# Top-1 experts and first MLP as unrolled, staggered loops; the given stage of the fast weights with products of 128 rows

### What is the reference?

```python
# B = 64 sequences, T = 92 tokens, D = 64
# 1. fast weights: what is given before the recurrence (H = 8 heads, DH = 32)
qkv = einsum('sbd,ed->sbe', layer_norm(x, g, b), slow_W)     # 64 -> 8 * (5 * 32 + 2) = 1296
q, k, v, rk, rv, beta, rbeta = split(qkv)
beta, rbeta = sigmoid(beta), sigmoid(rbeta)
q, k = sum_norm(elu(q) + 1), sum_norm(elu(k) + 1)
rk = softmax(rk)
# 2. first MLP (mixture of depths)
weights = x @ wr + br                       # one rating for each token
_, idx = top_k(weights, 46); sel = idx[:, :45]
y = gelu(x[sel] @ w1 + b1) @ w2 + b2        # 64 -> 256 -> 64
processed = zeros_like(x).at[sel].set(y * weights[sel])
out = processed + x
# 3. top-1 experts (E = 32 experts, 16 hidden units each)
idx = argmax(x @ router_w.T + router_b)
h = relu(einsum('nd,ndh->nh', x, W1[idx]) + b1[idx])
out = relu(einsum('nh,nhd->nd', h, W2[idx]) + b2[idx])
```

### What was edited?

In the given stage each sequence gets its own column block of `oT`, with zeros in the 64 rows of the other sequence, so that the products run over all 128 rows against the whole `w`; ScalarE copies the two halves with two instructions, and GpSimd clears `oT` once. In both other stages the loops are written out, the transposes read `xn` directly and the staging copy is gone, `xT` of the next group is made while this group is worked on, and credits given ahead of time are replaced by conditions on the group number. In the first MLP VectorE now adds the bias `b2` as it takes each output (the third product of each output is gone), the six ranking rounds lie between those takes, and the multiplication with `kept` and the two additions into `h` are done by group. In the top-1 experts the hidden products come in four chunks, each with its own semaphore step, with the next group's rating after the second chunk and the next group's transposes of the choice after the fourth.

```diff
@@ fw_given
-        oT = ctx.enter_context(nc.sbuf_tensor("fw_oT", [128, 2, T], F32))
+        oT = ctx.enter_context(nc.sbuf_tensor("fw_oT", [128, 2, 2, T], F32))
...
             nc.gpsimd.memset(zeros[:, :], 0.0).then_inc(zeroed, 1)
+            pool.wait_ge(zeroed, 1)
+            nc.gpsimd.memset(oT[:, :, :, :], 0.0).then_inc(zeroed, 1)
...
-                        ins = nc.tensor.matmul(ps[0:T, at:at + b - a], oT[u * D:(u + 1) * D, i % 2, :], w[u * D:(u + 1) * D, a:b], start=True, stop=True)
+                        ins = nc.tensor.matmul(ps[0:T, at:at + b - a], oT[:, i % 2, u, :], w[:, a:b], start=True, stop=True)
...
-                nc.scalar.activation(oT[:, i % 2, :], ps[0:128, TURN:TURN + T], ACT.Copy).then_inc(oT_ready, 1)
+                for u in range(2):
+                    own = slice(u * D, (u + 1) * D)
+                    ins = nc.scalar.activation(oT[own, i % 2, u, :], ps[own, TURN:TURN + T], ACT.Copy)
+                ins.then_inc(oT_ready, 1)
@@ depth_ffn
+X_BANK, H_BANK, Y_BANK, R_BANK = 0, 512, 1536, 3584
+NY = 4
+RANKS = range(0, KEPT, 8)
+WHEN = 9
 @block.gpsimd
 def _(pool):
...
+    nc.gpsimd.memset(xT[D:ROWS_PE, :, :], 0.0).then_inc(cleared, 1)
 @block.vector
 def _(dve):
     step = Chain(dve, steps)
...
+    def take(n):
+        dve.wait_ge(y_ready, n + 1)
+        at = Y_BANK + n % NY * 512
+        to = y[:, n * (G * D):(n + 1) * (G * D)].rearrange("p (b d) -> p b d", d=D)
+        nc.vector.tensor_tensor(to, ps[0:T, at:at + G * D].rearrange("p (b d) -> p b d", d=D), outer(b2[0:T, :], G), ALU.add).then_inc(y_read, 1)
+        dve.wait_ge(y_read, n + 1)
+    def finish(n):
+        own = slice(n * (G * D), (n + 1) * (G * D))
+        part = y[:, own].rearrange("p (b d) -> p b d", d=D)
+        nc.vector.tensor_tensor(m.h[:, own], m.h[:, own], m.xn[:, own], ALU.add)
+        step(nc.vector.tensor_tensor(part, part, inner(kept[:, n * G:(n + 1) * G], D), ALU.mult))
+        step(nc.vector.tensor_tensor(m.h[:, own], m.h[:, own], y[:, own], ALU.add))
     dve.wait_ge(weights, early.loaded)
     y3 = y[:, :].rearrange("p (b d) -> p b d", d=D)
     step(nc.vector.tensor_tensor(y3, m.xn[:, 0:F].rearrange("p (b d) -> p b d", d=D), outer(wr[:, :], B), ALU.mult))
     step(nc.vector.tensor_reduce(rating[:, :], y3, X, ALU.add))
     nc.vector.tensor_scalar(rated[:, :], rating[:, :], br[:, 0:1], None, ALU.add).then_inc(rating_ready, 1)
+    take(0)
     dve.wait_ge(rating_turned, 1)
...
+    step(nc.vector.tensor_copy(ratingT[:, :], ps[0:B, R_BANK:R_BANK + T]))
     step(nc.vector.tensor_copy(left[:, :], ratingT[:, :]))
...
+    for r, k in enumerate(RANKS):
         step(nc.vector.max(top[:, :], left[:, :]))
         if KEPT - k < 8:
             step(nc.vector.memset(top[:, KEPT - k:8], GONE))
         step(nc.vector.match_replace(left[:, :], top[:, :], left[:, :], GONE))
+        take(r + 1)
     nc.vector.scalar_tensor_tensor(keptT[:, :], left[:, :], GONE, ratingT[:, :], ALU.is_equal, ALU.mult).then_inc(kept_ready, 1)
+    for n in range(len(RANKS) + 1, WHEN):
+        take(n)
     dve.wait_ge(kept_turned, 1)
...
+    step(nc.vector.tensor_copy(kept[:, :], ps[0:T, R_BANK:R_BANK + B]))
+    for n in range(WHEN, NG):
+        take(n)
+        finish(n - WHEN)
+    for n in range(NG - WHEN, NG):
+        finish(n)
 @block.tensor
 def _(pe):
...
+    def turn_x(n):
+        if n >= 1:
+            pe.wait_ge(x_ready, n)
+        for q in range(G):
+            at = (n * G + q) * D
+            ins = nc.tensor.transpose(ps[0:D, X_BANK + q * T:X_BANK + (q + 1) * T], m.xn[:, at:at + D], m.ident[0:T, 0:T])
+        ins.then_inc(x_turned, 1)
+    def hidden(n):
+        pe.wait_ge(x_ready, n + 1)
+        if n >= 1:
+            pe.wait_ge(act_ready, n)
+        for k in range(2):
+            ins = nc.tensor.matmul(ps[:, H_BANK + 512 * k:H_BANK + 512 * k + GT], w1[:, k * 128:(k + 1) * 128], xT[:, n % 2, :], start=True, stop=True)
+        ins.then_inc(hidden_ready, 1)
+    def output(n):
+        pe.wait_ge(act_ready, n + 1)
+        if n >= NY:
+            pe.wait_ge(y_read, n - NY + 1)
+        for q in range(G):
+            at = Y_BANK + n % NY * 512 + q * D
+            for k in range(2):
+                ins = nc.tensor.matmul(ps[0:T, at:at + D], g[:, n % 2, k, q * T:(q + 1) * T], w2[:, k * D:(k + 1) * D], start=(k == 0), stop=(k == 1))
+        ins.then_inc(y_ready, 1)
     pe.wait_ge(weights, early.loaded)
...
+    pe.wait_ge(cleared, 1)
+    turn_x(0)
+    hidden(0)
+    for n in range(NG):
+        if n + 1 < NG:
+            turn_x(n + 1)
+        if n == 1:
+            pe.wait_ge(rating_ready, 1)
+            nc.tensor.transpose(ps[0:B, R_BANK:R_BANK + T], rated[:, :], m.ident[0:T, 0:T]).then_inc(rating_turned, 1)
+        if n == WHEN - 1:
+            pe.wait_ge(kept_ready, 1)
+            nc.tensor.transpose(ps[0:T, R_BANK:R_BANK + B], keptT[:, :], m.ident[0:B, 0:B]).then_inc(kept_turned, 1)
+        if n + 1 < NG:
+            hidden(n + 1)
+        output(n)
 @block.scalar
 def _(act):
...
+    def copy_x(n):
+        act.wait_ge(x_turned, n + 1)
+        if n >= 2:
+            act.wait_ge(hidden_ready, n - 1)
+        nc.scalar.activation(xT[0:D, n % 2, :], ps[0:D, X_BANK:X_BANK + GT], ACT.Copy).then_inc(x_ready, 1)
+    def gelu(n):
+        act.wait_ge(hidden_ready, n + 1)
+        if n >= 2:
+            act.wait_ge(y_ready, n - 1)
+        for k in range(2):
+            ins = nc.scalar.activation(g[:, n % 2, k, :], ps[:, H_BANK + 512 * k:H_BANK + 512 * k + GT], ACT.Gelu_apprx_tanh, bias=b1[:, k:k + 1])
+        ins.then_inc(act_ready, 1)
     act.wait_ge(weights, early.loaded)
...
+    act.wait_ge(cleared, 1)
+    copy_x(0)
+    for n in range(NG):
+        if n + 1 < NG:
+            copy_x(n + 1)
+        gelu(n)
 WIN = 8
@@ top1_experts
+X_BANK, R_BANK, C_BANK, H_BANK, O_BANK = 0, 512, 1024, 1536, 3584
 @block.gpsimd
 def _(pool):
...
+    nc.gpsimd.memset(xT[D:ROWS_PE, :, :], 0.0).then_inc(cleared, 1)
+    pool.wait_ge(cleared, 1)
+    nc.gpsimd.memset(xT[D:D + 1, :, :], 1.0).then_inc(cleared, 1)
+    pool.wait_ge(cleared, 2)
+    nc.gpsimd.memset(chosenT[:, :, :], 0.0).then_inc(cleared, 1)
+    pool.wait_ge(cleared, 3)
+    nc.gpsimd.memset(farT[:, :, :], 0.0).then_inc(cleared, 1)
 @block.tensor
 def _(pe):
+    def turn_x(n):
+        if n >= 1:
+            pe.wait_ge(x_ready, n)
+        for q in range(G):
+            at = (n * G + q) * D
+            ins = nc.tensor.transpose(ps[0:D, X_BANK + q * T:X_BANK + (q + 1) * T], m.xn[:, at:at + D], m.ident[0:T, 0:T])
+        ins.then_inc(x_turned, 1)
+    def rate(n):
+        pe.wait_ge(x_ready, n + 1)
+        if n >= 1:
+            pe.wait_ge(logits_read, n)
+        for q in range(G):
+            ins = nc.tensor.matmul(ps[0:T, R_BANK + q * E1:R_BANK + (q + 1) * E1], xT[:, n % 2, q * T:(q + 1) * T], wr[:, :], start=True, stop=True)
+        ins.then_inc(rated, 1)
+    def turn_chosen(n):
+        pe.wait_ge(chosen_ready, n + 1)
+        if n >= 1:
+            pe.wait_ge(far_ready, n)
+        for q in range(G):
+            ins = nc.tensor.transpose(ps[0:E1, C_BANK + q * T:C_BANK + (q + 1) * T], chosen[:, q, :], m.ident[0:T, 0:T])
+        ins.then_inc(chosen_turned, 1)
+    def hidden(n, k):
+        if n >= 1:
+            pe.wait_ge(relu_ready, (n - 1) * CH + k + 1)
+        at = H_BANK + 512 * k
+        nc.tensor.matmul(ps[:, at:at + GT], w1[:, k * 128:(k + 1) * 128], xT[:, n % 2, :], start=True, stop=False)
+        nc.tensor.matmul(ps[:, at:at + GT], spread[:, k * 128:(k + 1) * 128], farT[:, n % 2, :], start=False, stop=True).then_inc(hidden_ready, 1)
+    def output(n):
+        pe.wait_ge(relu_ready, (n + 1) * CH)
+        if n >= 1:
+            pe.wait_ge(added, n)
+        for q in range(G):
+            out = ps[0:T, O_BANK + q * D:O_BANK + (q + 1) * D]
+            for k in range(CH):
+                nc.tensor.matmul(out, hid[:, k, q * T:(q + 1) * T], w2[:, k * D:(k + 1) * D], start=(k == 0), stop=False)
+            ins = nc.tensor.matmul(out, chosenT[:, n % 2, q * T:(q + 1) * T], b2[:, :], start=False, stop=True)
+        ins.then_inc(out_ready, 1)
     pe.wait_ge(weights, early.loaded)
...
+    pe.wait_ge(cleared, 4)
+    turn_x(0)
+    rate(0)
+    turn_chosen(0)
+    for n in range(NG):
+        if n + 1 < NG:
+            turn_x(n + 1)
+        pe.wait_ge(far_ready, n + 1)
+        hidden(n, 0)
+        hidden(n, 1)
+        if n + 1 < NG:
+            rate(n + 1)
+        hidden(n, 2)
+        hidden(n, 3)
+        if n + 1 < NG:
+            turn_chosen(n + 1)
+        output(n)
 @block.scalar
 def _(act):
...
+    def copy_x(n):
+        act.wait_ge(x_turned, n + 1)
+        if n >= 2:
+            act.wait_ge(hidden_ready, (n - 1) * CH)
+        nc.scalar.activation(xT[0:D, n % 2, :], ps[0:D, X_BANK:X_BANK + GT], ACT.Copy).then_inc(x_ready, 1)
+    def relu(n, k):
+        act.wait_ge(hidden_ready, n * CH + k + 1)
+        if n >= 1 and k == 0:
+            act.wait_ge(out_ready, n)
```

(136 more changed lines are left out.)

4 lines of the change are left out of this document (removed).

### Where does the old version spend its time?

One profiled execution on the slowest core, in us unless ns is written; L12 is line 12 of the kernel. 1 busy time (PEld: TensorE's weight loads), 2 busy tenths in 40 slices (PEclk: granted clock), 3 DMA queues, 4 the chain that ended last, 5 costly groups with the idle time before them and its releaser, 6 DMA issues. The chain is left out here.

```text
span 8079.3 us, 205168 instructions
## 1 busy us (share of the span) xinstructions
PE 6033.6 (75%) x88426; PEld 4094.9 (51%) x88426; DVE 4768.1 (59%) x10343; ACT 2857.9 (35%) x5107; POOL 84.6 (1%) x162
## 2 busy tenths in 40 slices
PE   4977777775678875137676778888888888888798
PEld 3346665664678874125322335444444444444476
DVE  4862323224988872731587866666666666666643
ACT  2433332331000002001465335454454554554444
POOL 0000000000000000000000000000000000000000
PEclk9985555555788985656677989999999999999899
DMA  0221121111110000100000000000000000000000
GB/s 28 94 77 43 34 49 34 39 30 57 46 39 24 16 13 1 54 14 0 1 1 5 8 1 2 2 2 2 2 2 2 2 2 2 2 2 2 10 1 9
DMA packets 136044, 152.43 MB, mean 19 GB/s; under 512 B 30902, under 2 KB 116078, under 8 KB 135022
## 3 DMA queue, kind: packets, MB, share of 16 engines
q1 hardware_dynamic: 133791, 137.45, 6.2%
q10 hardware_dynamic: 1359, 1.95, 0.1%
HBM read 77.06 MB, written 62.50 MB: 17 GB/s over the span
## 5 line engine op out<-in xcount | busy, mean ns | idle before, releaser
L2628 PE MATMUL ps<-pal_onehot,pal_gram 128*92 128x465 f32 (+1 forms) x1536 | 781.4, 591 | 81.7 <-DVE pal_onehot L3040 81.4
L2796 ACT ACTIVATE pal_rext<-ps 92x465 f32<-92x465 f32 (+1 forms) x768 | 424.6, 553 | 704.6 <-PE ps L2628 704.6
L3040 DVE TENSOR_SCALAR pal_onehot<-ps,pal_key_sb 92x465 f32<-92x465 f32 (+1 forms) x768 | 520.8, 690 | 233.1 <-PE ps L2620 232.5
L2648 PE MATMUL ps<-pal_rel,pal_w_sb 128*128 128x450 f32 (+1 forms) x768 | 442.5, 661 | 185.7 <-DVE pal_rel L2988 185.7
L2638 PEld LDWEIGHTS ps<-pal_onehot,pal_rext 128*51 128x51 f32 x15872 | 440.0, 136 | 218.1 <-issue 93.5
L2638 PE MATMUL ps<-pal_onehot,pal_rext 128*51 128x45 f32 x15872 | 480.5, 226 | 53.0 <-ACT pal_rext L2796 37.4
L856 DVE TENSOR_TENSOR fs_share<-ps,fs_mask 128x384 f32<-128x384 f32 x64 | 30.1, 534 | 703.5 <-PE ps L645 703.5
L1068 PE MATMUL ps<-fr_terms,ident 123*123 123x192 f32 x2304 | 433.6, 352 | 0.0
L1072 PE MATMUL ps<-fr_terms,ident 123*123 123x192 f32 (+1 forms) x1560 | 332.9, 373 | 126.4 <-DVE fr_terms L1188 126.1
L1068 PEld LDWEIGHTS ps<-fr_terms,ident 123*123 123x123 f32 x2304 | 427.1, 206 | 0.0
L2806 ACT ACTIVATE pal_act<-ps,pal_b1s 128x450 f32<-128x450 f32 (+1 forms) x384 | 249.0, 648 | 468.2 <-PE ps L2648 466.0
(11 more groups left out here) (493 smaller groups left out, 12121.2 us busy)
## 6 DMA issues: line engine op xcount, KB each, us to landing
fw_fields<-fw_made SPq DMA_DIRECT2D x64, 460.0 KB
fs_xq<-fw_fields SPq DMA_DIRECT2D x32, 368.0 KB, 5.3
fr_z<-fw_z SPq DMA_DIRECT2D x32, 184.5 KB
fr_state<-fw_r SPq DMA_DIRECT2D x16, 369.0 KB
fs_xr<-fw_fields SPq DMA_DIRECT2D x32, 184.0 KB, 5.1
fs_xv<-fw_fields SPq DMA_DIRECT2D x32, 184.0 KB, 3.7
fs_xw<-fw_fields SPq DMA_DIRECT2D x32, 184.0 KB, 3.0
fw_r<-fs_r SPq DMA_DIRECT2D x64, 92.0 KB
```

Of the source, the lines that this page charges most:

```text
L2628: nc.tensor.matmul(ps[0:T, GATHER_AT[j % 2]:GATHER_AT[j % 2] + (u1 - u0) * KM], gram[:, :], onehot[:, h, u0 * KM:u1 * KM], start=True, sto ...
L2648: nc.tensor.matmul(ps[:, HIDDEN_AT[s % 2]:HIDDEN_AT[s % 2] + wide], w1[:, :], rel[:, s % 2, 0:wide], start=True, stop=True).then_inc(hidde ...
L2796: nc.scalar.activation(rext[0:T, h, u0:u1, 0:KM], ps[0:T, GATHER_AT[j % 2]:GATHER_AT[j % 2] + (u1 - u0) * KM].rearrange("t (s k) -> t s k" ...
L3040: nc.vector.tensor_scalar(onehot[0:T, h, u0 * KM:u1 * KM], ps[0:T, SPREAD_AT[j % 2]:SPREAD_AT[j % 2] + (u1 - u0) * KM], key[:, 0:1], None, ...
```

### How long did it take before?

| what | value |
|---|---|
| median of 3 runs | 8082.32 us (8081.27 to 8090.06) |
| profiled execution, its time and its span | 8081.05 us, 8079.3 us |
| TensorE matmul busy | 6033.6 us (75%) |
| VectorE, ScalarE, GpSimd busy | 4768.1, 2857.9, 84.6 us |
| given stage, first to last field product of VectorE | 183.8 to 507.1 us |
| first MLP, rating to the last addition | 3051.4 to 3233.2 us |
| top-1 experts, clearing of `farT` to the start of the last group's hidden activation | 3582.0 to 3907.0 us |

### Faster or slower?

Change in run time: -3.0%.

The changed kernel takes 7842.05 us as the median of three (7841.06 to 7845.29) against 8082.32 us. The ratio is 0.9701, with a 95% interval of 0.9679 to 0.9723: faster by 240 us.

The account below looks back on a forecast made before the run. The prediction took stores to bound the given stage, and serial work with waits and a low TensorE clock to hold both loops: 8082 - 4 (given stage) - 62 (first MLP) - 143 (top-1 experts) = 7873 us, range 7825 to 7945.

Parts of the forecast that it names:

- bound by its stores: Given stage: not bound by TensorE; VectorE waits 0.52 us for a store each sequence, so stores set a 5.04 us period.
- a gain of about 4 us: Given stage: products of 128 rows only make TensorE wait longer for the same stores; about 4 us out of 323.
- 6.5 us per group: First MLP: likeliest group time between 4.9 and 7.9 us; 104 us plus 16 against 182, giving 62 us.
- Both ends: First MLP: 3.0 us of work at full clock or 6.0 at 0.50, plus about 1.9 us wait: 4.9 to 7.9.
- The start and VectorE's tail: First MLP: 16 us added to the 104 us of the groups.
- some 9.7 us: First MLP before the change: 15 periods of this length from 3071.7 to 3219.0 us.
- 11.2 us per group: Top-1 experts: group time after the change, against 20.6 us; 180 us plus 12 against 335, giving 143 us.
- The product costs: Top-1 experts at full clock: hidden products two records in 0.62 us, 5.0 us; outputs 0.82 us per sequence, 3.3 us.
- The pause term: Top-1 experts: 1.4 us of remaining waits per group, with the next group's choice under the products.
- The rival: Both loops: clock stays 0.50, top-1 takes 22 us per group, VectorE's additions hold first MLP; 8100 us; slower by over 0.2%: 0.02.

### Why was the prediction right, and where its sizes were off?

**The cause.** Almost the whole gain of 240 us is in two loops: 159.0 us in the top-1 experts and 78.9 us in the first MLP. In both TensorE had been working group by group with pauses for other engines, at a granted clock of 0.67 in the top-1 experts and 0.50 in the first MLP. With the next group's transposes, rating and choice placed among this group's products, a top-1 group fell from 20.6 to 10.0 us: 4.9 us from TensorE's clock (busy 14.7 us at the granted clock 0.67 before, 9.8 us at 1.00 after, for the same products) and 5.7 us from pauses. Finishing each group before the next gave back 105.3 us of the 159.0. Making ScalarE wait for all four hidden chunks as well gave back another 40.3 us, and 13.4 us remain for all else, above all the written-out loop and the missing staging copy.

In the first MLP, finishing each group before the next gave back 36.4 us (30 to 40 us, as the overlapped stage differs between executions), with the granted clock at 0.50 throughout; 42.5 us are left for all else. By the traces of the kernel before and of that run they are three parts, which no run separates. TensorE's first transposes start 0.9 us behind the start of the rating instead of 14.7 us, because rating and ranking now lie beside its work: 13.8 us. A group costs 2.0 us less, 32 us in all: TensorE's busy time fell from 118.5 to 99.0 us with the bias products, and ScalarE's table loads of 1.28 us had lengthened the pause ahead of the hidden products from 0.64 to 1.92 us in every second group. VectorE's tail behind the last output is 3.5 us longer.

The Trainium skill, "TensorE: Matmul & The Clock Gate", Part 1, says that the default state of the clock is throttled and that activity releases it. The start of the overlapped top-1 loop agrees: the granted clock is 0.50 from 3503 to 3512 us, 0.77 in the next 10 us, in which TensorE is busy 9.75 us, and 1.00 from 3522 to 3630 us. In the group-by-group first MLP TensorE was busy 98.99 of 139.90 us, and the clock stayed at 0.50.

**The given stage was forecast to be bound by its stores, and was.** The prediction read from VectorE's waits that the stores set the period of 5.04 us, and still gave the stage a gain of about 4 us, for which no row speaks; it gained nothing. The period is 5.04 us after, too, and the stage took 321.9 us before, 322.1 us after, and 322.0 us with the 64-row products put back. TensorE's products of 512 columns fell from 237.5 to 172.7 us busy, and its idle time before them grew from 22.8 to 114.9 us, with the granted clock down from 1.00 to 0.82. With two of the five fields left out of each store the period fell to 4.56 us, so the stores do set the pace. That the period would then be TensorE's with 64 rows, as I held before that run, was wrong: it was 4.56 us with either shape, VectorE's own pace.

**The first MLP: right mechanism, mis-sized clock.** The prediction took 6.5 us per group, near the middle between full clock (4.9) and half clock (7.9), and so 62 us; measured are 5.3 us per group on average and 78.9 us. Both ends were nearly right: 4.63 us where the clock stays at 1.00, with a pause of 1.56 us (forecast 1.9) and work of 3.1 us (forecast 3.0), and 7.8 us with each group finished before the next and the clock at 0.50. The term that was off is the share of the two levels: the granted clock was 0.50 up to 3065 us, 0.70 up to 3078 us and 0.87 after that, since it still fell to 0.50 for some 3 us now and then. Where between the two ends the loop would come out was a guess, and it differs between executions: the same stage took 99.7 to 109.4 us. The start and VectorE's tail, forecast at 16 us, are 19 us (103.5 us less 16 groups of 5.3 us). The periods of the loop before, read as some 9.7 us, are 9.8 us; no term uses them.

**The top-1 experts: right mechanism, pauses too large.** Forecast were 11.2 us per group with 1.4 us of pauses, and a gain of 143 us; measured are 10.0 us with about 0.2 us, and 159.0 us. The product costs held: 0.82 us for the outputs of a sequence, and 0.62 us from one pair of hidden records to the next (0.78 us for a pair by itself). The pause term was too large because the choice lies fully under the hidden products, and the last activation under the next group's transposes, which leaves 0.25 us ahead of the outputs.

**The other side.** The rival was a clock that stays at 0.50 in both loops, 8100 us. It did not come: TensorE is busy 48.77 of 50 us in the top-1 loop and runs at 1.00, and the first MLP has a mean of 0.78.

The sum, 79 + 159 + 0, and 1.5 us of the unchanged window attention between them, gives the 239 us by which the spans differ. Against the forecast the two loops gained 17 and 16 us more and the given stage 4 us less.

### What carries over to other kernels?

When TensorE works in short turns between other engines, look at its granted clock before counting its waits: a loop at 0.50 to 0.67 has a second gain in it, and joining its stretches of work can collect both. A busy engine is not the limit of a stage: in the given stage TensorE was busy over 90% of the time, and taking 65 us from its 512-column products was worth nothing, because VectorE was already waiting for a store in every sequence. Hand over large outputs in chunks, each with its own signal, even where nothing else overlaps: in the top-1 loop with each group finished before the next, that alone was worth 40 us, about half of it from the clock. And where a loop sits between the two levels of the clock, expect its time to differ between executions and compare more than one.

### What did the runs show of the hardware?

Float32 products of 64 rows cost about twice as much per column as products of 128 rows, at a granted clock that reads 1.00. In the given stage with less to store, TensorE with 64 rows was busy 100.00 of 100 us at 1.00, and with 128 rows 64.55 us at 0.88, for the same 144 records. From one weight load to the next of a 512-column product it was 0.85 us with 64 rows and 0.43 us with 128 rows at the high level:

```profile
404.76 0.27 PEld L342 LDWEIGHTS ps<-fw_w,fw_oT 64*92 64x92 f32 x1 [0.58 <-issue]
...
405.61 0.27 PEld L342 LDWEIGHTS ps<-fw_w,fw_oT 64*92 64x92 f32 x1 [0.58 <-issue]
```

```profile
403.81 0.16 PEld L344 LDWEIGHTS ps<-fw_w,fw_oT 128*92 128x92 f32 x1 [0.27 <-issue]
404.24 0.16 PEld L344 LDWEIGHTS ps<-fw_w,fw_oT 128*92 128x92 f32 x1 [0.27 <-issue]
```

The 0.85 us are also what a product of 128 rows takes at the granted clock 0.50 (404.37 to 405.22 us in the kernel after). Why 64 rows are slow at a granted clock of 1.00 stays open. The clock of a loop doesn't follow the busy share alone: the group-by-group first MLP was busy 98.99 of 139.90 us (71%) at 0.50, the overlapped one 63.64 of 104 us (61%) at 0.78. The clock also falls without a long pause: in the overlapped first MLP it fell to 0.50 for some 3 us four times between 3079 and 3121 us, though no pause of TensorE was longer than 1.56 us from 3067 us on. And some 93 GB/s was all that the store queue gave, while the profile shows the DMA engines only 26 to 28% busy, the work of little more than 4 of the 16; why the stores use no more of them stays open.
